# A mixture-of-experts transformer block: the last sum onto the output rows as an accumulating DMA, with four buffers of products and loads two groups ahead

**Profiler page.** One profiled execution on the slowest core, in us unless ns is written; L12 is line 12 of the kernel. 1 busy time (PEld: TensorE's weight loads), 2 busy tenths in 40 slices (PEclk: granted clock), 3 DMA queues, 4 the chain that ended last, 5 costly groups with the idle time before them and its releaser, 6 DMA issues. The chain is left out here.

```text
span 428.3 us, 10796 instructions; the slowest of 8 cores (424.9 to 428.3 us)
## 1 busy us (share of the span) xinstructions
PE 390.5 (91%) x2649; PEld 249.8 (58%) x2649; DVE 376.8 (88%) x1479; ACT 339.1 (79%) x1074; POOL 333.9 (78%) x592
## 2 busy tenths in 40 slices
PE   5998797699999999999999998999999999989881
PEld 4676576566666665656666666666665555544430
DVE  4468799899999999989999998999899999979874
ACT  3366856589888899988988997999987788887972
POOL 6456646856998899998988998997578877777785
PEclk9999999999999999999999999999999999999997
DMA  6422002227568865784787676547324334334602
GB/s 171 87 76 71 30 2 51 51 51 112 113 135 86 136 125 124 121 128 107 130 137 135 136 115 144 91 106 133 83 69 90 80 81 93 89 73 106 142 27 73
DMA packets 37249, 41.86 MB, mean 98 GB/s; under 512 B 22851, under 2 KB 24643, under 8 KB 37188
## 3 DMA queue, kind: packets, MB, share of 16 engines
q1 hardware_dynamic: 32100, 22.76, 25.7%
q0 software_dynamic: 4944, 18.22, 22.9%
q10 hardware_dynamic: 144, 0.20, 0.2%
HBM read 9.31 MB, written 8.39 MB: 41 GB/s over the span
## 5 line engine op out<-in xcount | busy, mean ns | idle before, releaser
L706 ACT ACTIVATE prod<-px,gate 128x128 f32<-128x128 f32 x512 | 148.4, 394 | 14.4 <-PE px L561 13.3
L1127 DVE SCALAR_TENSOR_TENSOR acc<-px,gate,acc 128x128 f32<-128x128 f32 x312 | 106.2, 340 | 2.4
L559 PE MATMUL px<-we_h,x2h 128*128 128x512 f16 x256 | 96.8, 378 | 9.4 <-DVE acc L1127 6.1
L561 PE MATMUL px<-we_h,x2l 128*128 128x512 f16 x256 | 96.9, 379 | 0.0
L560 PE MATMUL px<-we_l,x2h 128*128 128x512 f16 x256 | 96.9, 378 | 0.0
L805 POOL TENSOR_SCALAR xn<-xa,nmean,rs 128x128 f32<-128x128 f32 x128 | 55.4, 444 | 20.4 <-ACT rs L660 20.4
L880 POOL TENSOR_TENSOR prod<-prod 128x640 f32<-128x640 f32 (+1 forms) x31 | 56.2, 1812 | 0.0
L829 POOL TENSOR_SCALAR xn<-x,nmean,rs 128x128 f32<-128x128 f32 x128 | 55.2, 440 | 0.2 <-ACT rs L660 0.2
L513 PE MATMUL pq<-mix,qt 128*128 128x256 f32 x224 | 54.4, 385 | 0.2 <-DVE qe L1020 0.2
L559 PEld LDWEIGHTS px<-we_h,x2h 128*128 128x128 f16 x256 | 24.8, 97 | 48.6 <-issue 38.9
L513 PEld LDWEIGHTS pq<-mix,qt 128*128 128x128 f32 x224 | 40.5, 190 | 7.5 <-issue 1.8
(11 more groups left out here) (172 smaller groups left out, 991.7 us busy)
## 6 DMA issues: line engine op xcount, KB each, us to landing
prod<-prod POOLq DMA_DIRECT2D x23, 640.0 KB, 6.0
xa<-in_x SPq DMA_DIRECT2D x32, 256.0 KB, 3.2
out<-acc SPq DMA_DIRECT2D x31, 256.0 KB, 2.9
prod<-prod POOLq DMA_DIRECT2D x6, 512.0 KB, 5.1
prod<-in_L_ffn_expert_w SPq DMA_DIRECT2D x1, 512.0 KB
x1s<-rows SPq DMA_TRANSPOSE x20, 4.1
out<-acc SPq DMA_DIRECT2D x2, 128.0 KB, 1.9
wq<-in_L_conv_w_qkv ACTq DMA_DIRECT2D x1, 192.0 KB, 3.4
```

The source lines that it names most:

```text
L559: mm(bank, hi, we_h[:, w], start=True, stop=False)
L561: mm(bank, lo, we_h[:, w], start=False, stop=True).then_inc(S["exps" if half else "expv"], 1)
L706: last = af(prod[:, m % PR, e, tile_of(t)], unit_bank(m, 2 * t + 1)[:, e * P:(e + 1) * P], ACT.Copy, scale=gate[:, m % 2, t, HALF + e:HALF ...
L1127: v.scalar_tensor_tensor(out=a, in0=unit_bank(m, 2 * t)[:, e * P:(e + 1) * P], scalar=gate[:, m % 2, t, e:e + 1], in1=x2[:, m % X2, tile_o ...
```

**Starting point.**

| what | value |
|---|---|
| time, median of 3 runs | 429.31 us (428.95 to 429.82) |
| the profiled execution's own time | 430.09 us |
| its span, slowest core (the cores: 424.9 to 428.3) | 428.3 us |
| busy, share of the span: PE, DVE, ACT, POOL | 91%, 88%, 79%, 78% |
| `pairs` DMA issue on POOL, L866 | 29 times, mean 969 ns |
| `ysum` on POOL, L880 | 31 times, mean 1812 ns |
| `y` on POOL, L900 | 31 times, mean 1268 ns |
| DMA from issue to landing: pairs (640 KB), load, store | 6.0, 3.2, 2.9 us |
| traffic of the software DMA queue | 18.22 MB, 22.9% of 16 engines' span |

**Computes.**

```python
x = x + conv_ref(layernorm(x), w_qkv, w_out, b_out, ln_scale)   # linear attention over the 4096 rows of an image,
                                                                # 4 heads of 32, then layernorm * ln_scale
t = x.reshape(B, H * W, 128)
n = layernorm(t)
probs = softmax(n @ router_w + router_b)                        # 8 experts
top_p, top_i = top_k(probs, 2); top_p /= top_p.sum()
expert_out = einsum('bnd,edc->bnec', n, expert_w) + expert_b
t = t + sum over the two chosen experts of top_p * expert_out   # the sum that the change moves is the end of this one
```

**Modification.**

`y` of groups 0 to 28 becomes an accumulating DMA from `prod` onto `acc`, issued by GpSimd; groups 29 and 30 stay additions on GpSimd, group 31 stays on VectorE. `prod` gets a fourth buffer. In GpSimd's order `ysum` moves from behind `pairs` to ahead of `xn2` in the main, drain and tail phases. SyncE issues loads two groups further ahead from slot 12 on.

```diff
-SUMMED_BY_DMA = dict(pairs=29, ysum=0, y=0)
-PR = 3
+LOAD_AHEAD = 12
+SUMMED_BY_DMA = dict(pairs=29, ysum=0, y=29)
+PR = 4
 ORDER main:
-        pool=("qn prepare xn1 xn2 gb gc pairs ysum rlo1 gate sum3 y gap"),
+        pool=("qn prepare xn1 ysum xn2 gb gc pairs rlo1 gate sum3 y gap"),
 ORDER drain:
-        pool=("qn xn2 gb gc pairs prepare ysum gate sum3 y gap"),
+        pool=("qn ysum xn2 gb gc pairs prepare gate sum3 y gap"),
 ORDER tail:
-        pool=("xn2 prepare gb gc pairs ysum gate sum3 y gap"),
+        pool=("ysum xn2 prepare gb gc pairs gate sum3 y gap"),
 SyncE:
             for n in range(4, SLOTS):
-                if n < M:
-                    load(n)
+                for m in (n,) if n < LOAD_AHEAD else (n, n + 1, n + 2) if n == LOAD_AHEAD else (n + 2,):
+                    if m < M:
+                        load(m)
```

**Outcome.** The edit cost 4.0% of the run time.

The changed kernel takes 446.75 us, median of 4 runs (446.6 to 447.71); the kernel before beside it takes 429.56 us (428.95 to 430.8). The ratio is 1.0405, 95% interval 1.0382 to 1.0429: slower by 4%. The profiled execution's slowest core has a span of 445.6 us (438.3 to 445.6 over the cores; 424.9 to 428.3 before).

A forecast was written before the change was run, and what follows sets the result against it. A ring of steps around the engines was taken to set each slot. 429.3 + 6 (main) + 7 (drain) + 1 (tail) - 3 (load waits) - 3 (missed slack) gave about 437 us, range 427 to 445.

The forecast's parts named there:

- The ring: Each slot: gap, qn, xn1, xn2, x2t, experts, output product, router, top, gap; ysum enters it, costing about 1.5 us of queue.
- the slack of 1.0 us before x2t: Main slot, between xn2's end and x2t's start: 1.0 us absorbs part of ysum; in drain only 0.36 us.
- +6 us in main: Some 13 main slots, each growing by about 0.5 us once ysum's queue time exceeds the slack.
- +7 in drain: 8 drain slots, each growing by 0.8 to 1.1 us from ysum's move.
- +1 in the tail: Tail grows by 1 us; there the new DMA and the store also come close to holding up VectorE.
- slack not seen: Ring slack that was missed, in the drain above all, may take off another 3 us.
- The step that failed: New DMA and store come close to holding up VectorE, named for the tail only, within its +1 us.
- The loads: Earlier loads remove VectorE's waits for x after the first slots, at most 6.4 us; half kept, -3 us.
- The DMA for y: GpSimd, outside the ring: addition replaced by a DMA issue; gain of 0.4 to 0.6 us only lengthens the wait before gap.
- The strongest way to the other side: TensorE and VectorE close up 5.70 us from x2t to gap, whole load wait goes: about 425 us; chance of faster 0.24.

**Why the prediction was wrong.**

The direction was right and the size was not: 437 us forecast (427 to 445), 446.75 us measured. The main cause of the outcome is one edit, the move of ysum ahead of xn2 in GpSimd's order: made alone in the kernel before, it gives 445.26 us; taken back alone out of the changed kernel, it gives 429.94 us. It acts in two ways, and the prediction had only one: it lengthens a ring of steps, and it makes the store leave its buffer of `acc` too late.

- The ring. The prediction said that gap, qn, xn1, xn2, the transposition x2t, the router, top and gap close a ring in each slot, and that ysum, 1.5 us of GpSimd's queue, was being put into it. That holds. Where nothing else disturbs (the changed kernel with eight buffers of `acc`), a main slot (slots 15 to 33) is 11.60 us in place of 11.33: GpSimd's part of the ring grows by 1.53 us, the slack of 1.0 us before x2t is used up, and TensorE and VectorE close their part up from 5.70 to 5.40 us. In the drain phase (slots 33 to 41) 8 slots take 85.4 us in place of 80.5, and 80.5 again as soon as ysum stands behind xn2.
- The size of the ring's terms. Forecast was +6 us in main, +7 in drain, +1 in the tail, less 3 for slack not seen. With the store's wait taken away, the ring costs 3.9 us in main (209.7 against 205.8), 4.9 in drain, 1.1 in the tail: 9.9 against 11, and 11.9 us in the kernel's time (441.26 against 429.36). This part was about right in sum, with some luck: a main slot grew by 0.27 us where 0.5 was forecast and a drain slot by 0.6 where it was 0.8 to 1.1, and the 3 us taken off for slack not seen, a guess, made up for it.
- The step that failed. The prediction let the new DMA and the store come "close to holding up VectorE" in the tail only, with nothing for it in main. In the changed kernel VectorE waits 13.9 us for the store that must empty its buffer of `acc`, and eight buffers in place of four bring main from 215.4 to 209.7 us, the time from 446.75 to 441.26. That is 5.5 us that stood nowhere in the sum, and without them the time would lie inside the range. The way there: ysum ahead of pairs moves the pairs DMA later in the slot, from 3.6 us ahead of the transposing DMA to 2.1 us ahead of it. The transposing DMA then takes 2.1 us of SyncE's queue to issue, not 1.35, and the store behind it 1.25 us, not 0.58: about half of the delay each. SyncE works in order, and the load stands behind both. The store's issue ends 0.70 us after the start of gap, where it ended 0.39 us ahead of it, and the store lands after VectorE wants the buffer. Three runs bear this out: with ysum behind xn2, the transposing DMA moved still later in the slot and four buffers, main is 219.8 us; with ysum back behind pairs and that DMA just as slow (2.1 us) but 1.5 us earlier, main is 206.6 us; with ysum behind xn2, the DMA as slow and the store as late but eight buffers, main is 205.8 us.
- In the kernel with only ysum moved the same lateness arrives by the load: loads there are not early, and VectorE waits 17.6 us for x and 0.7 us for the store. Early loads don't cure it; the store carries it then.
- Which of the two ways sets main is not a sum. With the late store alone (ysum behind xn2 and so outside the ring, four buffers) main is 215.8 us; with the longer ring alone (ysum ahead of xn2, eight buffers) 209.7; with both, 215.4; with neither, 205.8. In main the longer of the two sets the slot, mostly the wait for the buffer; in drain it is the ring alone. In the whole time each of them alone costs some 11 to 12 us (440.3 against 429.44, and 441.26 against 429.36), both together 17.4.
- The loads, the second miss. The prediction took 3 us off for VectorE's waits for x. With the loads alone moved ahead, 6.2 us of these waits went and the time fell by 0.8 us only, within the noise.
- The DMA for y. The prediction put y's gain outside the ring and gave it nothing. That holds: with GpSimd's order put back and eight buffers of `acc`, the kernel with y's DMA takes 429.36 us, and the kernel before beside it 429.16.
- The sum in the kernel's own time. 429.36 us with neither effect, 11.9 more for the ring and 5.5 more for the late store on top make the 446.75 measured. The forecast had +11 for the ring, nothing for the store and -3 for the loads. Of the 9.4 us between the two, 5.5 are the store, 3 the loads and 0.9 the ring. Why the two issues on SyncE grow longer stays open.

The strongest way to the other side, that TensorE and VectorE close up their part of the ring, happened by 0.3 us of the 1.5 in a main slot.

**What to carry to other kernels.**

Look for the steps of a slot that follow each other around the engines and back; an operation outside that ring costs nothing by the ring, and inside it at most its queue time less the slack (0.27 us a slot here, for 1.53 us of queue and 1.0 us of slack). Outside the ring it can still cost: with ysum out of the ring but ahead of the pairs DMA the kernel took 440.3 us. Before moving an operation ahead of a DMA issue, follow also what the later DMA does to the in-order queue that issues the loads and stores, up to the buffer that the last of them sets free. A wait that shows much idle time (6.2 us here) may be worth under 1 us, and another of 13.9 us be worth 5.5: only taking it away tells.

**What the runs showed of the hardware.**

- The transposing DMA from SyncE takes 1.35 us of its queue (median over the main slots of all cores) when it is issued 3.6 us behind the 640 KB pairs DMA of GpSimd, and 2.11 to 2.13 us when 2.1 us behind it, in all six kernels that bring them this close. The issue of the 256 KB store behind it takes 0.57 to 0.58 us in the former and 1.17 to 1.31 us in these six. The landing of the transposing DMA goes with its issue: 3.3 to 4.1 us against 5.6 to 6.3 us. At 3.1 us behind, with rlo1 moved late, the issue was 1.5 us and the landing 6.2 us. The Trainium skill, "DMA: Bandwidth & Descriptors", section "SWDGE vs HWDGE vs iDMA", says that queues of both kinds feed the same DMA engines and that each engine takes them in turn; the longer landings here agree with it. Why the issue itself grows longer no run here shows.
- An accumulating DMA of 256 KB within SBUF lands 4.4 to 4.5 us after its issue in the undisturbed order and 5.8 us in the changed kernel. Its issue is reported at 0.88 us, against the 1.27 us of the addition it replaces. What it holds of GpSimd's queue can't be read, as GpSimd waits for VectorE right behind it; the issue of pairs, reported at 0.89 us, is followed by the next start after 0.62 us.
- GpSimd's ysum is reported at 1.86 us behind a DMA issue and at 1.53 us elsewhere, yet the next operation starts 1.50 and 1.52 us after it: the longer figure only overlaps the DMA issue ahead of it.
